# Causal attention: the diagonal's mask goes from TensorE to VectorE, two heads at a time

### What is the reference?

```python
qh = qp.reshape(b, sq, NH, HD).transpose(0, 2, 1, 3)
kh = k.reshape(b, sk, NH, HD).transpose(0, 2, 1, 3)
vh = v.reshape(b, sk, NH, HD).transpose(0, 2, 1, 3)
scores = jnp.einsum('bhqd,bhkd->bhqk', qh, kh) * inv_sqrt_d
causal = jnp.tril(jnp.ones((sq, sk), dtype=bool))
scores = jnp.where(causal, scores, jnp.finfo(scores.dtype).min)
attn = jax.nn.softmax(scores, axis=-1)
out = jnp.einsum('bhqk,bhkd->bhqd', attn, vh)
out = out.transpose(0, 2, 1, 3).reshape(b, sq, H)
return out @ Wout.T
```

### What does the change do?

VectorE adds the mask, kept in fp32 in SBUF and repeated over both heads, to the diagonal part of two PSUM banks at once, and then takes both maxima with one reduction. The mask product of TensorE and its bf16 identity go. The semaphores count sets of two pairs in place of pairs. The value products of the group before stand behind pairs 1 and 3 in place of 0 and 2, and the copy of the result on ScalarE behind pair 3 in place of 2.

```diff
-    FIRST, LAST, MOVE, RES = (5, 7), (0, 2), 2, 5
+    FIRST, LAST, MOVE, RES = (5, 7), (1, 3), 3, 5
...
+    SETS = PAIRS // H
...
-        ident16, mask = sb("ident16", [P, P], BF16), sb("mask", [P, P], BF16)
+        mask = sb("mask", [P, P])
...
-                pe.wait_ge(maxed, PAIRS * g + n + 1)
-                pe.matmul(score[n % 4][:, 0:width], qT[r][0:USED, h, t * P:(t + 1) * P], kT[r][0:USED, h, 0:width], start=True, stop=True)
-                pe.matmul(score[n % 4][:, t * P:width], ident16[:, :], mask[:, :], start=False, stop=True,
-                          skip_group_check=True).then_inc(scored, 1)
+                if h == 0:
+                    pe.wait_ge(maxed, SETS * g + n // H + 1)
+                mm = pe.matmul(score[n % 4][:, 0:width], qT[r][0:USED, h, t * P:(t + 1) * P], kT[r][0:USED, h, 0:width], start=True, stop=True)
+                if h == H - 1:
+                    mm.then_inc(scored, 1)
...
-            def maximum(g, n):
-                t, h = tile_head(n)
-                dve.wait_ge(scored, PAIRS * g + n + 1)
-                dve.tensor_reduce(maxima[:, h, t:t + 1], score[n % 4][:, 0:P * (t + 1)], AX.X, ALU.max).then_inc(maxed, 1)
+            over_heads = mask[:, :].rearrange("p (h s) -> p h s", h=1).to_broadcast([P, H, P])
+
+            def mask_and_maximum(g, m):
+                t, _ = tile_head(H * m)
+                first = 512 * (H * m % 4)
+                scores = room.psum[:, first:first + 512 * H].rearrange("p (h s) -> p h s", h=H)
+                diagonal = scores[:, :, t * P:(t + 1) * P]
+                dve.wait_ge(scored, SETS * g + m + 1)
+                dve.tensor_tensor(diagonal, diagonal, over_heads, ALU.add).then_inc(masked, 1)
+                dve.wait_ge(masked, SETS * g + m + 1)
+                dve.tensor_reduce(maxima[:, :, t], scores[:, :, 0:P * (t + 1)], AX.X, ALU.max).then_inc(maxed, 1)
...
-                for n in range(PAIRS):
+                for m in range(SETS):
                     if ahead >= LEAD:
-                        maximum(s + LEAD, n)
-                    if n == RES and not is_first(s):
+                        mask_and_maximum(s + LEAD, m)
+                    if m == RES // H and not is_first(s):
                         finish(s - 1)
```

More of the change, by code:

```diff
@@ L1325, in stage_attend_causal @@
         landed, put, v_landed = ([k.sems(ctx, nm, f"{n}{r}")[0] for r in range(SLOTS)] for n in ("landed", "put", "v_landed"))
-        (keys_cleared, cleared, consts, scored, maxed, max_split, max_turned, max_out, scoredT, exped, selected, valued, res_moved, turned_res,
+        (keys_cleared, cleared, consts, scored, masked, maxed, max_split, max_turned, max_out, scoredT, exped, selected, valued, res_moved, turned_res,
          inv_made, finished) = k.sems(
-            ctx, nm, "keys_cleared cleared consts scored maxed max_split max_turned max_out scoredT exped selected valued res_moved turned_res "
+            ctx, nm, "keys_cleared cleared consts scored masked maxed max_split max_turned max_out scoredT exped selected valued res_moved turned_res "
             "inv_made finished")
@@ L1366, in _ @@
             pool.memset(split[:, :, :, :].bitcast(F32), 0.0).then_inc(cleared, 1)
-            pool.memset(ident16[:, :], 0.0).then_inc(cleared, 1)
             pool.memset(mask[:, :], 0.0).then_inc(cleared, 1)
-            pool.wait_ge(cleared, 3)
-            pool.affine_select(out=ident16[:, :], in_=ident16[:, :], compare_op=ALU.not_equal, fill=1.0, base=0,
-                               pattern=[[-1, P]], channel_multiplier=1).then_inc(consts, 1)
+            pool.wait_ge(cleared, 2)
             pool.affine_select(out=mask[:, :], in_=mask[:, :], compare_op=ALU.is_ge, fill=MASKED, base=0,
                                pattern=[[-1, P]], channel_multiplier=1).then_inc(consts, 1)
-        CONSTS = 2
+        CONSTS = 1
         @block.sync
@@ L1478, in turn_results @@
                 mm.then_inc(turned_res, 1)
-            pe.wait_ge(consts, CONSTS)
             for g in range(LEAD):
@@ L1543, in _ @@
         def _(dve):
-            dve.sem_inc(maxed, 4)
+            dve.sem_inc(maxed, 2)
             dve.sem_inc(finished, 1)
             dve.wait_ge(consts, CONSTS)
-            def maximum(g, n):
-                t, h = tile_head(n)
-                dve.wait_ge(scored, PAIRS * g + n + 1)
-                dve.tensor_reduce(maxima[:, h, t:t + 1], score[n % 4][:, 0:P * (t + 1)], AX.X, ALU.max).then_inc(maxed, 1)
+            over_heads = mask[:, :].rearrange("p (h s) -> p h s", h=1).to_broadcast([P, H, P])
[8 more added lines that the diff above has]
+                dve.tensor_reduce(maxima[:, :, t], scores[:, :, 0:P * (t + 1)], AX.X, ALU.max).then_inc(maxed, 1)
             def split_maxima(g, place):
                 hi, lo = split[:, 0:H, 0, :], split[:, 0:H, 1, :]
-                dve.wait_ge(maxed, 4 + PAIRS * (g + 1))
+                dve.wait_ge(maxed, 2 + SETS * (g + 1))
                 if not (isinstance(g, int) and g < 1):
@@ L1575, in _ @@
             for g in range(LEAD):
-                for n in range(PAIRS):
-                    maximum(g, n)
+                for m in range(SETS):
+                    mask_and_maximum(g, m)
                 if g < 2:
```

### What does the profiler show before the change?

How to read it: one execution, slowest core, us unless ns; L and a number is a source line. 1 busy time by engine, 2 the same in 40 slices (tenths; PEclk the granted TensorE clock), 3 DMA queues, 4 the chain that set the end, 5 groups by cost and what they waited for, 6 DMA issues and landing times. The chain is left out here.

```text
span 3653.9 us, 54942 instructions
## 1 busy us (share of the span) xinstructions
PE 3081.5 (84%) x15744; PEld 2113.5 (58%) x15744; DVE 2217.6 (61%) x3833; ACT 1749.4 (48%) x3082; POOL 546.9 (15%) x1150
## 2 busy tenths in 40 slices
PE   4379997899843999658997789999897899979998
PEld 2167886655632888523332577888786333338886
DVE  5876445566352333479995534666556999836555
ACT  5652223345322555337776433566433577754343
POOL 2320000044403000131111310222111011100000
PEclk8699998799976999859999899999998799979999
DMA  4444445865513333343220432666543322103323
GB/s 149 157 135 147 139 140 189 274 158 142 196 58 124 104 108 109 104 120 100 80 61 24 153 136 86 223 242 234 191 146 107 109 79 63 37 21 98 96 93 115
DMA packets 240799, 460.91 MB, mean 126 GB/s; under 512 B 57412, under 2 KB 73924, under 8 KB 240114
## 3 DMA queue, kind: packets, MB, share of 16 engines
q1 hardware_dynamic: 207314, 342.59, 30.3%
q0 software_dynamic: 22480, 96.23, 7.7%
q10 hardware_dynamic: 10864, 20.45, 1.5%
HBM read 342.73 MB, written 113.77 MB: 125 GB/s over the span
## 5 line engine op out<-in xcount | busy, mean ns | idle before, releaser
L1827 DVE TENSOR_REDUCE at_maxima<-psum 128x1 f32<-128x512 f32 (+1 forms) x768 | 620.8, 861 | 36.5 <-PE psum L1735 30.8
L1808 ACT ACTIVATE at_probs<-psum 128x512 f32<-128x512 f32 x1024 | 528.9, 604 | 209.5 <-PE psum L1751 209.5
L1751 PE MATMUL psum<-at_qT,at_kT 50*128 50x512 f32 x1024 | 375.8, 456 | 71.9 <-ACT at_probs L1808 54.2
L1735 PE MATMUL psum<-at_kT,at_qT 48*128 48x512 f32 x1024 | 387.2, 483 | 12.3 <-DVE at_maxima L1827 9.3
L1751 PEld LDWEIGHTS psum<-at_qT,at_kT 50*128 50x128 f32 x1024 | 170.1, 189 | 364.6 <-ACT at_probs L1808 241.8
L1764 PE MATMUL psum<-at_probs,at_vals 128*32 128x512 f32 x2048 | 281.1, 622 | 0.0
L728 PE MATMUL psum<-ffn_w_hi,ffn_hid_hi 128*128 128x512 f32 x768 | 270.9, 393 | 2.8 <-ACT ffn_hid_hi L776 2.8
L486 PE MATMUL psum<-ident,n_normed 128*128 128x128 f32 x512 | 99.1, 360 | 192.7 <-ACT n_normed L449 128.6
L587 ACT ACTIVATE ffn_w_hi<-ffn_w_raw 128x512 fp32r<-128x512 f32 x262 | 161.8, 633 | 157.6 <-PE psum L733 101.1
L595 DVE TENSOR_TENSOR ffn_w_lo<-ffn_w_raw,ffn_w_hi 128x512 fp32r<-128x512 f32 x262 | 176.8, 687 | 77.5 <-ACT ffn_w_hi L587 76.3
L733 PE MATMUL psum<-ffn_w_hi,ffn_hid_lo 128*128 128x512 f32 x768 | 207.1, 391 | 6.7 <-DVE ffn_hid_lo L834 6.7
(11 more groups left out here) (402 smaller groups left out, 7017.1 us busy)
## 6 DMA issues: line engine op xcount, KB each, us to landing
ffn_w_raw<-in_stream SPq DMA_DIRECT2D x262, 256.0 KB, 2.6
ffn_w_hi<-quantized SPq DMA_DIRECT2D x66, 512.0 KB, 3.5
ffn_w_hi<-quantized SPq DMA_DIRECT2D x65, 256.0 KB, 3.1
at_qT<-q_hi SPq DMA_DIRECT2D x256, 64.0 KB, 2.3
ffn2a_w_raw<-in_shared2a SPq DMA_DIRECT2D x26, 512.0 KB
qz_raw<-in_stream SPq DMA_DIRECT2D x16, 768.0 KB, 4.8
quantized<-qz_quant POOLq DMA_DIRECT2D x16, 768.0 KB, 3.8
gathered<-zeros SPq DMA_DIRECT2D x1, 12288.0 KB
```

What stands on the lines that cost most here:

```text
L1735: mm = pe.matmul(score[n % 4][:, :], qT[r][half(par, USED), jj, t * P:(t + 1) * P], kT[r][half(par, USED), :], start=True, stop=True)
L1751: pe.matmul(scoreT[turn_of(n)][:, :], kT[r][half(h % 2, USED + 2), t * P:(t + 1) * P], qT[r][half(h % 2, USED + 2), h // 2, :], start=True ...
L1808: act.activation(probs[n % RING][:, :], scoreT[turn_of(n)][:, :], ACT.Exp, scale=factor).then_inc(exped, 1)
L1827: dve.tensor_reduce(maxima[g % 2][:, h:h + banks, t], scores, AX.X, ALU.max).then_inc(maxed, 1)
```

### How long did it take before?

| what | value |
|---|---|
| time, median of 3 runs | 3641.54 us (3637.69 to 3655.68) |
| profiled execution, its own time | 3655.66 us |
| its span in the profile | 3653.9 us |
| TensorE busy over the span | 3081.5 us (84%) |
| VectorE busy | 2217.6 us (61%) |
| ScalarE busy | 1749.4 us (48%) |
| GpSimd busy | 546.9 us (15%) |
| the stage's products for maxima | start 696.0 to 928.1 us |

### What was expected?

VectorE was to become the bound: 4.65 + 1.68 + 0.56 - 0.58 = 6.31 us, about 6.9 us with gaps. The slot falling from 7.20 us, in 29 slots 9 us, gave 3633 us, range 3617 to 3654 us.

### What happened to the run time?

About level: a run takes 0.49% less time than it did.

| | before | after |
|---|---|---|
| time, median of 20 runs each | 3641.63 us | 3623.76 us |
| lowest and highest run | 3634.03 and 3660.55 us | 3619.09 and 3644.59 us |
| slot in the steady stretch | 7.20 us | 6.63 us |
| span of the profiled execution | 3653.9 us | 3618.6 us |

The ratio of the times is 0.9951, with a 95% interval of 0.9938 to 0.9963: the kernel got 17.9 us shorter. The 20 runs of one and the same kernel lie up to 27 us apart here, so the slot of the stage, which repeats to 0.01 us from slot to slot, is the finer measure of what the change did. The two profiled executions are 35.3 us apart, twice the gain of the medians: outside the stage they differ too, so their spans are no measure of the change.

A forecast was written before the change was run, and what follows sets the result against it.

The forecast's parts named there:

- TensorE sets the slot of the old kernel: In the stage's steady stretch, TensorE's order of products sets the 7.20 us slot; VectorE has 2.5 us to spare.
- 0.06 to 0.10 us for each mask product: On TensorE, dropping eight mask products a slot frees 0.5 to 0.8 us, to 6.4 to 6.7 us.
- VectorE becomes the bound at about 6.9 us a slot: VectorE's work grows from 4.65 to 6.31 us, about 6.9 us with gaps; the next slot's first product waits for its finish.
- the wait of a reduction for its addition: On VectorE, each of four reductions a slot waits 0.14 us for its addition, 0.56 us in all.
- the 0.6 us that were allowed for lost overlap and for gaps in the split and the finish: On VectorE, reductions that no longer overlap and existing gaps raise the slot from 6.31 to about 6.9 us.
- Four additions at 0.42 us: VectorE's four mask additions of 256 elements per partition cost 0.42 us each, 1.68 us a slot.
- reductions of two heads at the price of their elements: On VectorE, one reduction for two heads saves four starts of about 0.15 us, 0.58 us a slot.
- Moving two value products by one place moves little: In TensorE's order, placing two value products one place later was said to move little; no size given.
- The way to the other side: VectorE's addition in PSUM costs 0.69 us with longer waits: slot 7.9 us, kernel 3662 us; slower by over 0.5%: chance 0.12.
- 29 slots: The stage's slots falling from 7.20 to about 6.9 us, 9 us in all.

### Why was the prediction right or wrong?

The prediction gave 3633 us, the measured median is 3623.76 us; the direction was right, the size was half: 9 us were forecast, 17.9 us came. That the time lies inside the stated range of 3617 to 3654 us is owed to the width of the range, as the engine that was to set the slot was the wrong one. The main cause of the outcome is the time that TensorE no longer spends on eight mask products a slot. With these products left out and nothing else changed, the slot fell from 7.20 to 6.46 us and the kernel took 3622.17 us, a ratio of 0.9951, the same as that of the change. With all of the change in place but the mask products kept as well, the slot was 7.17 us.

- **That TensorE sets the slot of the old kernel** was read from its full 90 us of busy time in the steady stretch. Right: with nothing but its mask products left out, the slot fell.
- **0.06 to 0.10 us for each mask product**, 0.5 to 0.8 us a slot. Right: 0.74 us a slot, 0.09 us each, where the record of one shows 0.23 us. The Trainium skill, "TensorE: Matmul & The Clock Gate", section "Wait — 56ns, not 53.3ns?", has 55.6 ns from start to start for products of 128 columns at full clock; by that, as an estimate, eight would cost 0.45 us. The runs show 0.74 us. The neighbours here are of another type and have weights of their own to load; which of the two makes the difference no run separates.
- **VectorE becomes the bound at about 6.9 us a slot.** This is the step that failed. VectorE needs 6.32 us at most, as a slot of 7.11 us in which it stood still for 0.79 us shows (the changed kernel with the value products put back in their old places), and in the changed kernel, with slots of 6.63 us, it still waits for TensorE, 0.20 us in most slots. Mis-sized was the wait of a reduction for its addition, taken as 0.14 us from the gap between a reciprocal and the multiplication behind it; it is 0.03 us (the addition ends at 802.49, the reduction starts at 802.52), over four sets 0.44 us less. The 0.14 us were no price of a wait: the old kernel's trace has them for the 24 finishes inside the loop, and 0.03 to 0.04 us for the 8 that are written out behind it, between the same two instructions with the same wait. The other 0.14 us between 6.9 and 6.32 us are in the 0.6 us that were allowed for lost overlap and for gaps in the split and the finish. The gaps take 0.34 us (0.14 in the finish, 0.04, 0.04 and 0.12 around the split), and most of the overlap was kept: an addition starts 0.08 us before the recorded end of the reduction in front of it.
- **Four additions at 0.42 us, and reductions of two heads at the price of their elements.** Right: 0.42 us, and 1.23 us for 1024 elements. The Trainium skill, "VectorE: DVE Perf Modes", section "The TRN2 errata — SBUF-src ops pay a fixed extra latency per instruction", gives (N+151)/0.96 ns for an fp32 addition, 0.424 us for 256 elements; the trace agrees, with PSUM as one source and as the target too. With the heads apart VectorE needed 7.28 us a slot and the kernel took 3649.19 us, no faster than before, so joining them is what makes VectorE's part fit: it saves 0.96 us or a little more.
- **Moving two value products by one place moves little.** On TensorE it does: with that move alone in the old kernel the slot was 7.17 us. With the mask on VectorE it is decisive: with the move taken back, the slot was 7.11 us and the kernel took 3636.60 us, as VectorE waited 0.79 us for the second head's scores and TensorE then waited for the maxima. The prediction looked at the move from TensorE's side only, and missed that a set of two heads is complete only behind whatever stands between them.
- **The wait that nobody priced.** Of the 0.74 us that TensorE was freed of, 0.57 us came through. The missing 0.17 us are nearly all one wait: the first value products of a group overwrite what ScalarE's copy of the result reads, and the change had put that copy one pair later. With the last value products and the copy behind them moved one pair forward, the distance from the score product to these value products went from 0.37 to 0.21 us, the 0.21 us of the old kernel without mask products; so they had waited 0.16 us. The slot went to 6.58 us only, since VectorE then waited 0.28 us in most slots for its second set and ended the finish later, and TensorE's next slot, which waits for the finish, started 0.08 us later on the mean.
- **The way to the other side** had an addition in PSUM at 0.69 us with longer waits. It did not come; VectorE at 7.28 us with the heads apart shows how near such a slot is: about 1 us more on VectorE, and the gain is gone.

The sum of what the traces show is 26 slots x 0.573 us = 14.9 us (the prediction counted 29 slots), and the stage as a whole is 15.6 us shorter in one pair of profiled executions. That the median fell by 17.9 us is within its interval of 13.5 to 22.6 us.

### What carries over to other kernels?

When one engine is full and another has idle time, price the moved work by start-to-start distances in the very chain it will join, not by the gap seen behind another kind of instruction; here 0.11 us a set, 0.14 us in the estimate and 0.03 us in the trace, turned the bound from one engine to the other. Work that is moved should be joined to few large instructions (0.96 us a slot here), and once instructions take in pairs, put what stands between the two members of a pair behind them. After the move look for the next wait at once: a copy that reads what the freed engine is about to overwrite took 0.16 us of 0.74 us back.

### What did the runs show of the hardware?

- A reduction on VectorE that waits on a semaphore of the addition just before it started 0.03 to 0.04 us after that one's recorded end. One that need not wait for the multiplication in front of it started 0.08 us before that one's recorded end (old kernel, 805.86 + 0.42 = 806.28, start at 806.20). So the wait costs about 0.11 us from start to start. The Trainium skill, "VectorE: DVE Perf Modes", section "The DRAIN you can't avoid", has eight copies that take the same time with a semaphore after each as with one after the last, so that the semaphore costs nothing extra there; the trace of this case does not agree for an addition and a reduction that waits for it, by the 0.11 us above. Between a reciprocal and the multiplication that reads it there are 0.14 to 0.16 us in the 24 groups of the loop, and 0.03 to 0.04 us in the 8 groups written out behind it (old kernel; the first two rows are in the loop, the last two behind it). In the loop the place that the multiplication writes to depends on the loop's counter; that this is the reason was not tested.

```profile
805.51 0.21 DVE L1569 RECIPROCAL at_inv<-psum 128x8 f32<-128x8 f32 x1 [1.11 <-PE psum L1477]
...
805.86 0.42 DVE L1572 TENSOR_TENSOR a_y<-psum,at_inv 128x256 f32 x1
...
913.51 0.21 DVE L1569 RECIPROCAL at_inv<-psum 128x8 f32<-128x8 f32 x1 [1.11 <-PE psum L1477]
913.75 0.42 DVE L1572 TENSOR_TENSOR a_y<-psum,at_inv 128x256 f32<-128x256 f32 x1
```

- A product of 128 columns between two products of another type has a price that depends on its place: in the timelines of the old kernel and of the one without mask products, a pair of score products of 256 columns each, the mask product included where there is one, takes 0.37 and 0.24 us from start to start, one of 384 columns 0.50 and 0.46 us.
- In the kernel with the heads apart, where VectorE never waits for TensorE, two slots of 7.75 us stand among those of 7.28 us, eight slots apart, as the loop has eight slots to a turn. In them VectorE stands still for 0.4 us between the last maximum and the split. In the changed kernel two such waits take 0.5 us together and lengthen no slot. That the turn of the loop is the reason was not tested.
